# Key projections of all tiles first, query weights cast into their slots, bf16 weight copies written from the slots

## What was changed

`PRE` takes the keys of all four tiles, then the values of all four. The two query halves are cast from `wts` into slots 0 and 1, when the key weights there are used and copied. The bf16 copies of the K, V and Q matrices are written from the slots to `wsc` by SyncE (`keep`); only the other four matrices are cast from DRAM to DRAM, two of them behind the query halves and two behind the first tile loads of the second sequence. The spills move from GpSimd's queue to SyncE's. The tiles of the second sequence change buffers.

```diff
-    pre = kv0[0][0] + kv0[1][0] + kv0[0][1] + kv0[1][1]
-    pre += kv0[2][0] + kv0[2][1] + kv0[3][0] + kv0[3][1]
+    pre = [g for tb in range(NT) for g in kv0[tb][0]] + [g for tb in range(NT) for g in kv0[tb][1]]
...
+CAST = 6
...
-        KV1_X = ("xra", "xka", "rg", "xb")
+        KV1_X = ("xka", "rg", "xra", "xb")
...
# sync: load(i)
-                e.wait_ge(s_wsc[MAT[w[0]]], 16)
+                e.wait_ge(s_wsc[MAT[w[0]]], 32)
+                if i - 4 < CAST:
+                    e.wait_ge(s_wsc[MAT[USES[i - 4][0]]], 32)
                 e.wait_ge(s_group, T.of("group", *ENDS_USE[USES[i - 4]]))
...
+            def keep(i):
+
                 w = USES[i]
+                e.wait_ge(s_wf[i % 4], 16 * (i // 4 + 1))
+                e.dma_start(half_of(wsc, MAT[w[0]], w[-1]), WS[i % 4][:, :]).then_inc(s_wsc[MAT[w[0]]], 16)
...
+            for i in range(CAST):
+                keep(i)
+            for g in STREAM:
...
+                if w and ENDS_USE[w] == g and USE[w] + 4 >= CAST:
+                    load(USE[w] + 4)
+                if g[0] in ("kk", "kv"):
+                    spill(g)
...
# gpsimd
+            def cast_half(i):
+                w = USES[i]
+                if i >= 4:
+                    e.wait_ge(s_wsc[MAT[USES[i - 4][0]]], 32)
+                    e.wait_ge(s_group, T.of("group", *ENDS_USE[USES[i - 4]]))
+                e.dma_start(WS[i % 4][:, :], half_of(wts, MAT[w[0]], w[-1])).then_inc(s_wf[i % 4], 16)
+
+            def cast_matrix(m):
+                for h in range(2):
+                    e.dma_start(half_of(wsc, m, h), half_of(wts, m, h)).then_inc(s_wsc[m], 16)
...
             cast_half(0)
             cast_half(1)
             load_x("xb", 1)
+            load_x("xka", 2)
+            load_x("rg", 3)
             cast_half(2)
             cast_half(3)
-            load_x("xka", 2)
-            load_x("rg", 3)
-            for m in (WQ, WK, WV, WO, FR, FK, FV):
-                e.dma_start(bass.AP(wsc, m * 2 * 128 * 4096, [[4096, 256], [1, 4096]]),
-                            bass.AP(wts, m * 2 * 128 * 4096, [[4096, 256], [1, 4096]])).then_inc(s_wsc[m], 16)
-            load_x("xka", NT + 1, "kv0", 2, 3, 1)
-            load_x("rg", NT + 2, "kv0", 3, 3, 1)
-            load_x("xra", NT, "q", 0, 7)
+            cast_half(4)
+            cast_half(5)
+            cast_matrix(WO)
+            cast_matrix(FR)
+            load_x("xka", NT, "kv0", 2, 3, 1)
+            load_x("rg", NT + 1, "kv0", 3, 3, 1)
+            load_x("xra", NT + 2, "q", 0, 7)
+            cast_matrix(FK)
+            cast_matrix(FV)
             for b in range(END):
                 for g, k0, k1 in FILL.get(b, []):
                     if k1 < 8:
                         continue
-                    if g[0] in ("kk", "kv"):
-                        spill(g)
-                        if g == ("kv", 3, 3, 1):
-                            load_x("xb", 2, *g)
+                    if g == ("kv", 3, 3, 1):
+                        load_x("xb", 2, *g)
```

More of the change, by code:

```diff
@@ L248, in group @@
                     if use is not None:
-                        if USE[use] < 4:
-                            e.wait_ge(s_wf[USE[use]], 16)
+                        if USE[use] < CAST:
+                            e.wait_ge(s_wf[USE[use] % 4], 16 * (USE[use] // 4 + 1))
                         else:
-                            e.wait_ge(s_w[USE[use] % 4], 16 * (USE[use] // 4))
+                            e.wait_ge(s_w[USE[use] % 4], T.of("w", USE[use]))
                     if kind in ("kk0", "kv0"):
@@ L255, in group @@
                     elif kind in ("kk", "kv"):
-                        e.wait_ge(s_x[KV1_X[g[1]]], 32)
+                        e.wait_ge(s_x[KV1_X[g[1]]], T.of("x", "kv", NT + g[1]))
                     elif kind == "q":
@@ L578, in load, with spill @@
                 w = USES[i]
-                e.wait_ge(s_wsc[MAT[w[0]]], 16)
+                e.wait_ge(s_wsc[MAT[w[0]]], 32)
+                if i - 4 < CAST:
+                    e.wait_ge(s_wsc[MAT[USES[i - 4][0]]], 32)
                 e.wait_ge(s_group, T.of("group", *ENDS_USE[USES[i - 4]]))
-                e.dma_start(WS[i % 4][:, :], half_of(wsc, MAT[w[0]], w[-1])).then_inc(s_w[i % 4], 16)
+                e.dma_start(WS[i % 4][:, :], half_of(wsc, MAT[w[0]], w[-1])
+                            ).then_inc(s_w[i % 4], T.inc(f"w{i % 4}", i, by=16))
+                T.at["w", i] = T.now(f"w{i % 4}")
+            def keep(i):
+                w = USES[i]
+                e.wait_ge(s_wf[i % 4], 16 * (i // 4 + 1))
+                e.dma_start(half_of(wsc, MAT[w[0]], w[-1]), WS[i % 4][:, :]).then_inc(s_wsc[MAT[w[0]]], 16)
+            def spill(g):
+                n = KVN[g]
+                e.wait_ge(s_dve, T.of("dve", "ev", *g))
+                if g[0] == "kk":
+                    _, tb, hp = g
+                    dst = bass.AP(kdr, hp * 128 * S + tb * QT, [[S, 128], [1, QT]])
+                    src = KST[n % 2][:, :]
+                else:
+                    _, tb, tt, half = g
+                    dst = bass.AP(vdr, half * 4 * S + (tb * 4 + tt) * 128, [[NHP * S, 128], [S, 4], [1, 128]])
+                    src = bass.AP(KST[n % 2], 0, [[QT, 128], [128, 4], [1, 128]])
+                e.dma_start(dst, src).then_inc(s_spill[n % 2], 16)
             def residual(p, pair):
@@ L598, in sync @@
                 w = weight_use(g)
-                if w and ENDS_USE[w] == g:
+                if w and ENDS_USE[w] == g and USE[w] + 4 >= CAST:
                     load(USE[w] + 4)
+                if g[0] in ("kk", "kv"):
+                    spill(g)
                 if g[0] == "v" and g[2] % 2 == 1 and g[2] > 1:
@@ L614, in load_x @@
                     T.at["x", "q", u] = T.now(f"x_{name}")
+                if u >= NT and name == KV1_X[u - NT]:
+                    T.at.setdefault(("x", "kv", u), T.now(f"x_{name}"))
             def cast_half(i):
                 w = USES[i]
[L618 to L631, removed]
+                if i >= 4:
[5 more added lines that the diff above has]
+                    e.dma_start(half_of(wsc, m, h), half_of(wts, m, h)).then_inc(s_wsc[m], 16)
             def reload(hp):
```

## The program it belongs to

```python
q = jnp.einsum('bsm,hmd->bhsd', x, kernel[0])
k = jnp.einsum('bsm,hmd->bhsd', x, kernel[1])
v = jnp.einsum('bsm,hmd->bhsd', x, kernel[2])
scores = jnp.einsum('bhsd,bhtd->bhst', q, k) * scale
attn = jax.nn.softmax(scores, axis=-1)
out = jnp.einsum('bhst,bhtd->bhsd', attn, v)
...                                   # heads joined, then WO
x = _layernorm(x + attention)
...
xr = mu_r * x + (1.0 - mu_r) * x_prev     # x_prev: one token back
xk = mu_k * x + (1.0 - mu_k) * x_prev
r = jax.nn.sigmoid(xr @ W_r.T)
k_act = jnp.square(jax.nn.relu(xk @ W_k.T))
x = _layernorm(x + r * (k_act @ W_v.T))
```

## Where the time went without the edit

| what | value |
|---|---|
| time, median of 3 runs | 1844.82 us (1844.22 to 1846.54) |
| time of the profiled execution | 1845.89 us |
| its span on the slowest core | 1844.4 us |
| PE busy | 1586.8 us, 86% of the span |
| ACT busy | 1178.4 us, 64% |
| DVE busy | 932.6 us, 51% |
| software DMA queue | 67.12 MB, 17.7% of 16 engines' span |
| hardware DMA queue | 102.78 MB, 16.5% |

### Its profile

How to read it: one execution, slowest core, us unless ns; L and a number is a source line. 1 busy time by engine, 2 the same in 40 slices (tenths; PEclk the granted TensorE clock), 3 DMA queues, 4 the chain that set the end, 5 groups by cost and what they waited for, 6 DMA issues and landing times.

```text
span 1844.4 us, 34395 instructions; the slowest of 8 cores (1837.6 to 1844.4 us)
## 1 busy us (share of the span) xinstructions
PE 1586.8 (86%) x11827; PEld 532.9 (29%) x12032; DVE 932.6 (51%) x1595; ACT 1178.4 (64%) x1377; POOL 80.4 (4%) x141
## 2 busy tenths in 40 slices
PE   5982799999899899999999999999989999797564
PEld 2440233333223223222322232223222322232221
DVE  1330133333645683468346834683468346825746
ACT  0000366667787789768976897689768976895030
POOL 1000012121000000000000000000000000000000
PEclk9995899999999999999999999999999999999777
DMA  9999931123132323234432132223221123113211
GB/s 148 126 119 128 207 84 44 44 87 115 47 82 91 104 70 92 82 125 138 138 125 104 70 92 81 103 70 92 82 103 69 69 81 104 47 64 120 92 46 46
DMA packets 33956, 172.11 MB, mean 93 GB/s; under 512 B 4160, under 2 KB 4160, under 8 KB 20544
## 3 DMA queue, kind: packets, MB, share of 16 engines
q0 software_dynamic: 13136, 67.12, 17.7%
q1 hardware_dynamic: 20656, 102.78, 16.5%
HBM read 178.27 MB, written 39.85 MB: 118 GB/s over the span
## 4 chain that ended last, share of the span: by engine, by line
PE 64%; DVE 12%; issue 10%; ACT 7%; DMA 4%; another core or an unknown queue 2%; DVEq 0%; ACTq 0%; POOL 0%; POOLq 0%; SPq 0%
PE psg L293 38%; PE pspv L326 11%; PE psa L310 6%; ACT pb L388 5%; PE psb L310 5%; PE psden L333 4%; DMA ws<-wsc 2%; DVE xka L542 2%; DVE xra L542 1%; DVE tb L487 1%; DVE scr L521 1%; DVE tb L490 1%; DMA ws<-wts 1%; DVE scr L535 1%
## 5 line engine op out<-in xcount | busy, mean ns | idle before, releaser
L388 ACT ACTIVATE pb<-psa 128x1024 bf16<-128x1024 f32 x512 | 525.5, 1026 | 296.6 <-PE psa L310 291.3
L388 ACT ACTIVATE pb<-psb 128x1024 bf16<-128x1024 f32 x512 | 524.6, 1025 | 0.0
L293 PE MATMUL psg<-xra,ws 128*128 128x512 bf16 x1152 | 292.7, 394 | 136.9 <-DMA ws<-wsc 53.4
L326 PE MATMUL pspv<-pb,vtb 128*32 128x512 bf16 x4096 | 319.0, 388 | 7.4 <-DVE pvs L488 7.3
L310 PE MATMUL psb<-qa,ktb 64*128 64x512 bf16 x1024 | 198.0, 381 | 24.5 <-ACT pb L388 23.5
L310 PE MATMUL psa<-qa,ktb 64*128 64x512 bf16 x1024 | 201.7, 390 | 11.3 <-ACT pb L388 6.4
L333 PE MATMUL psden<-pb,one 128*32 128x512 bf16 x2048 | 201.9, 384 | 0.0
L293 PEld LDWEIGHTS psg<-xra,ws 128*128 128x128 bf16 x1216 | 108.4, 100 | 315.5 <-issue 219.4
L487 DVE COPY tb<-psden 64x512 f32<-64x512 f32 x64 | 44.4, 693 | 243.8 <-PE psden L333 243.1
L293 PE MATMUL psg<-qa,ws 128*128 128x512 bf16 x484 | 127.3, 397 | 35.2 <-DVE mean L503 20.0
L293 PE MATMUL psg<-xka,ws 128*128 128x512 bf16 x607 | 146.8, 380 | 3.2 <-issue 2.2
(11 more groups left out here) (65 smaller groups left out, 1490.7 us busy)
## 6 DMA issues: line engine op xcount, KB each, us to landing
ws<-wsc SPq DMA_DIRECT2D x82, 1024.0 KB, 5.2
y<-xh SPq DMA_DIRECT2D x32, 512.0 KB, 5.9
outh<-outb POOLq DMA_DIRECT2D x32, 512.0 KB, 3.1
wsc<-wts POOLq DMA_DIRECT2D x7, 2048.0 KB, 128.6
xb<-xh POOLq DMA_DIRECT2D x8, 1024.0 KB, 11.5
ws<-wts POOLq DMA_DIRECT2D x4, 1024.0 KB, 29.8
kdr<-kst POOLq DMA_DIRECT2D x32, 128.0 KB, 2.1
vdr<-kst POOLq DMA_DIRECT2D x32, 128.0 KB, 2.3
```

The costliest lines, as they stand in the source:

```text
L293: m = e.matmul(G[b][:, :], lhsT, rhs, start=(k == 0), stop=(k == 7), skip_group_check=True)
L326: e.matmul(PV[32 * q:32 * q + 32, :], VTB[:, at:at + 32], pb(2 * b + i)[:, 512 * (q % 2):512 * (q % 2) + 512], start=(kt == 0), stop=(kt = ...
L388: e.activation(pb(2 * b + i), SC[i][:, :], AF.Exp, scale=SCALE).then_inc(s_exp, 1)
```

## Measured

Run time went down by 1.4%.

The kernel takes 1820.38 us (median of four) with the change, beside 1844.52 us before it: a ratio of 0.9863, with a 95% interval of 0.9843 to 0.9882. That is about 25 us gained, where the prediction had 51 us. A gain of 1.4% is less than the 2% that count as faster here, so the outcome is the "same" of the prediction, to which it gave a chance of 0.02. In the profiled executions the span of the slowest core went from 1844.4 to 1818.5 us. One of the four executions, of 1982.83 us, and a fifth of 1879.83 us ran with a lower clock on one half of the chip, and neither is in the ratio.

What follows compares the result with a forecast made beforehand. Up to attention, the prediction took TensorE to be bound by waits for weights behind saturated DMA queues. Removing both stops, with clock and gaps, gains 59 us; spills take back 8: 1844.8 - 59 + 8 = 1794 us, range 1780 to 1815.

Steps and rivals of the forecast that it cites:

- the gain up to attention: From the start to the first attention scores: attention starts near 147 us instead of 206.49 us, 59 us earlier.
- The term for the spills: At the second sequence's spills, now sharing the hardware queue with weight loads and residual: 8 us lost, at most 25.
- The stops before the queries: Before the first query group and second query half: TensorE's waits of 22.7 and 30.7 us both go, 53.4 us.
- All loads before their use: Up to attention: all tile loads and value weights have landed before TensorE asks for them; no size given.
- I take 8 us off, of at most 25: Third spilled group, near 183 us: it may wait for the hardware queue's backlog, costing 8 us, at most 25.
- the right backlog: Hardware queue near 183 us: spills share it with four weight loads and the residual; last two casts run until about 195 us.
- unlikely slow case: Reload of key weights: six copies of 43 us in turn, landing near 322 us, 89 us behind; 1934 us, slower 0.03.
- The slower way that the prediction named: Six 1 MB copies, each as slow as the 43 us half: key weights 89 us late, 1934 us; slower 0.03.

## Looking back

### Why the prediction was wrong

The direction and the gain up to attention were right. The term for the spills (the stores of the second sequence's keys and values to DRAM) was far too small, 8 us where the wait was 33.2 us, and so the time came out at 1820.38 us, above the range of 1780 to 1815 us.

The main cause of the measured outcome, stated outright: the change takes away both of TensorE's stops for the query weights (53.4 us) and starts attention 59.6 us earlier, but this carries the spills of the second sequence's keys into the time in which the FK and FV casts (two feed-forward weight matrices, copied from f32 to bf16 within DRAM) fill the DMA engines. There the first spill takes 41.0 us to land and TensorE stands 33.2 us for its buffer. With nothing changed but those two casts queued behind the last spill, the wait fell to 1.4 us and the ratio to the kernel before went from 0.9863 to 0.9679. That is 59 us gained, as much as attention starts earlier.

- **The stops before the queries.** The prediction had both gone, attention near 147 us and the second sequence's key weights wanted at 174 us. The trace shows 146.88 and 173.75 us. Cast straight into their slots, with no DRAM-to-DRAM casts ahead of them, the query weights landed at 81.0 and 91.7 us (issued at 71.52 and 78.43 us), over 40 us before TensorE wanted them.
- **All loads before their use.** The prediction had every tile and value weight landed before TensorE asks. Nearly: TensorE waited 1.5 us for the second tile. Beside that it waited only for the first weights at the start, 19.1 us, where the kernel before had waited 20.5 us.
- **"I take 8 us off, of at most 25."** This is the step that failed, the term for the spills in the prediction's sum, 1844.8 - 59 + 8 us. The prediction named the right wait, of the third spilled group, for the right backlog, but sized it wrongly. The wait was 33.2 us, beyond even the 25 us that the prediction set as the most. The kernel before had waited 1.0 us at the same place. So the 59.6 us of lead, less 33.2 us and plus 1.0 us, leave 27.4 us at the fifth key group (246.97 against 219.58 us). At the end of the span 25.9 us are left.
- **Why the size was off.** The prediction let the backlog drain with the last cast, near 195 us, and gave no working for the 8 us. The last cast landed at 201.3 us and a tile load behind it at 207.6 us. The hardware queue then still held its own: residual loads to 212 us, two weight loads to 215.5 and 217.9 us, then the spill at 218.3 us. While the casts ran it had moved only 0.10 MB in 10 us. A row at hand pointed to it: in the kernel before, one half of the query weights had taken 43.06 us under casts of this kind, and the prediction used this price for its unlikely slow case and not for the spill.
- **Which part of the backlog.** With the spills back on the software queue alone the wait was still 25.2 us (ratio 0.9812), because there they stand behind the casts; with the residual loads alone out of their way it was 26.5 us (ratio 0.9822). Each is worth some 7 to 9 us; the casts are worth the whole. With the casts in place but in rows of 1024 elements, 2 KB each as bf16, the waits still came to 26.0 us together (17.6 and 8.4 us); why the second came is open.
- **The slower way that the prediction named**, six copies of 43 us one after another, did not come: the six copies were issued between 19 and 92 us, the last landed 44 us later at 136 us, and the key weights for the second sequence were in their slots when TensorE wanted them at 173.75 us.

### What to carry to other kernels

A stage that starts earlier meets transfers that it never met before: take the new time of each later stage, look at what the DMA queues hold at that moment, and price the first small transfer there by what such a transfer took under the same load, not by its unloaded time. Bulk transfers that are wanted late (here two weight matrices, cast 229 us later at no cost to TensorE) belong behind the small ones that free a buffer soon; this is shown for this kernel alone. Changing the queue of the small transfer helps little when the large ones are ahead of it on one queue and crowd it out on the other.

### What the runs showed of the hardware

Where both DMA queues had been moving packets for a while, they got them in nearly equal number whatever their size: 52 to 52 with 21 KB on average against 2 KB (1.11 against 0.10 MB in 10 us), 46 to 42 with the residual loads later, when the hardware queue's packets were 8 KB (1.02 against 0.34 MB), and 405 to 409 once the casts ran in rows of 1024 elements (0.74 against 0.79 MB). In these 10 us the shorter rows gave the hardware queue eight times the bytes and cost the casts a third of theirs. The count was less even from 150 to 160 us of the changed kernel, 180 on the software queue to 230. It was not even at all where a new transfer was issued on a hardware queue that had run empty or nearly so: a weight load issued at 161.03 us, in the kernel with the residual loads later, moved no packet up to 168 us, while the software queue got 20 from 162 us on. With the casts in short rows, spills issued at 203.7 and 205.6 us got 16 packets against 288 from 205 to 210 us.

The wait cost a little beyond itself. The windows of TensorE in the changed kernel (stretch, its length, busy us, matmuls, granted clock, DMA share, GB/s):

```profile
182.00:186.00 4.00, 4.00 (x40) 1.00 1.00 115
186.00:219.50 33.50, 0.36 (x8) 0.56 0.85 181
219.50:224.00 4.50, 4.20 (x11) 0.50 0.20 62
224.00:228.00 4.00, 4.00 (x39) 1.00 0.09 33
```

The granted clock went from full (2.4 GHz) to half (1.2 GHz) in the stretch in which TensorE stood, and was still at half in the 4.5 us after it. With the casts in short rows, a key group of eight matmuls took 3.57 us right behind either wait; at full clock such a group took 1.90 us.
